# Router with stationary weight columns, and filler products ahead of the next batch's projections

## What was changed

Three things are done. The router keeps the nine weight columns stationary and streams 512 tokens past them: four wide products give nine rows of logits in `ps[0]`, VectorE copies these to SBUF, and four small products with the identity turn them to token order in `ps[1]`. Its place moves: ahead of the next batch's `dt_projection(2, 3)`, with a down product ahead of `dt_projection(0, 1)`, and the turning behind another down product. In `between(0)` alone, 64 filler products stand ahead of `x_projection` and 20 behind it. VectorE's softplus is cut in two around the copy.

```diff
@@ -249,6 +249,7 @@
         mbuf = sb("mbuf", [P, 4, L])
         th, act_a = mbuf[:, 0, :], mbuf[:, 1, :]
         gated = mbuf[:, 0:2, :]
+        logit_row = mbuf[:, 0, :]
         hfs = mbuf[:, 2:4, :]
         hf = hfs[:, 0, :]
         hhi = sb("hhi", [P, 2, L], F16)
@@ -275,7 +276,7 @@
 
         names = """consts conv_in win_in const_dve const_act const_dve2 ids_ok
             ctx_in xn_in xt_in bn_stats bn_aggr ln1 rstd_ok shift_ok z_ok tz_ok gate_ok inproj xp_ok conv tanh_u u_ok
-            xproj_ok xdbl_ok bc_stored dt_ok dtv_ok e1_ok ln_ok x_ok corr_ok delta_ok y_init
+            xproj_ok xdbl_ok bc_stored dt_ok dtv_ok e1_ok ln_ok x_ok logit_rows rows_ok corr_ok delta_ok y_init
             front_ok dbu_first dbu_ready da_n scan_n prod_ready y_pe
             yg x1_ok mean_ok xc_ok sq_ok var_ok ln2 rs_ok xnorm xh_ok xl_ok logits lg_ok top_ok topi_ok
             gap_ok e2_ok den_ok p1_ok tsg sgt_ok x1_ps x1tok_ok x16_ps x16_ok x16_stored
@@ -586,8 +587,15 @@
                                          start=(k == 0), stop=(k == KT - 1))
                     last.then_inc(s["inproj"], 1)
 
+            def keep_busy(bank, n):
+
+                for _ in range(n):
+                    pe.matmul(bank[:, 0:P], ones16[:], ones16[:], start=True, stop=True, skip_group_check=True)
+
             def x_projection(bb):
                 pe.wait_ge(s["xp_ok"], ET * bb + ET)
+                if bb == 1:
+                    keep_busy(ps_y[0], 64)
                 for e in range(ET):
                     pe.wait_ge(s["u_ok"], ET * bb + e + 1)
                     last = pe.matmul(ps_y[0][0:XD, :], xproj[:, e, :], du[:, e, :], start=(e == 0), stop=(e == ET - 1))
@@ -631,11 +639,16 @@
                 last.then_inc(s["var_ok"], 1)
 
             def router(bb):
-                pe.wait_ge(s["xnorm"], ET * (bb + 1))
+                for e in range(ET):
+                    pe.wait_ge(s["xnorm"], ET * bb + e + 1)
+                    last = pe.matmul(ps[0][0:R, :], rout[:, e, :], tb[:, e, :], start=(e == 0), stop=(e == ET - 1))
+                last.then_inc(s["logit_rows"], 1)
+
+            def logits_turned(bb):
+                pe.wait_ge(s["rows_ok"], bb + 1)
                 for t in range(ET):
-                    for e in range(ET):
-                        last = pe.matmul(ps[0][:, t * 16:t * 16 + R], tb[:, e, t * P:(t + 1) * P], rout[:, e, :],
-                                         start=(e == 0), stop=(e == ET - 1))
+                    last = pe.matmul(ps[1][:, t * 16:t * 16 + R], logit_row[0:R, t * P:(t + 1) * P], ident[0:R, 0:R],
+                                     start=True, stop=True, skip_group_check=True)
                 last.then_inc(s["logits"], 1)
 
             def turn(bb, t):
@@ -738,14 +751,20 @@
                 some_downs(1)
                 if ahead:
                     x_projection(bb + 1)
+                    if bb == 0:
+                        keep_busy(ps_y[1], 20)
+                    some_downs(1)
                     dt_projection(bb + 1, (0, 1))
+                    router(bb)
+                    dt_projection(bb + 1, (2, 3))
                     some_downs(1)
-                    dt_projection(bb + 1, (2, 3))
-                    router(bb)
+                    logits_turned(bb)
                     some_downs(CH)
                 else:
                     some_downs(2)
                     router(bb)
+                    some_downs(1)
+                    logits_turned(bb)
                     for t in range(ET):
                         turn(bb, t)
                         some_downs(2)
@@ -843,16 +862,11 @@
                 if not opening:
                     expert_down(i - 1, 1 - slot, expert_of(i - 1), not (isinstance(i, int) and i <= 2))
 
-            def keep_busy(n):
-
-                for _ in range(n):
-                    pe.matmul(ps[1][:, 0:P], ones16[:], ones16[:], start=True, stop=True)
-
             pe.wait_ge(s["const_dve"], 5)
-            keep_busy(40)
+            keep_busy(ps[1], 40)
             pe.wait_ge(s["win_in"], 16)
             in_projection(0, range(ET))
-            keep_busy(60)
+            keep_busy(ps[1], 60)
             pe.wait_ge(s["consts"], NCONST)
             pe.wait_ge(s["const_dve"], 5)
             pe.matmul(ps[0][:, 0:P], ones16[:], tri[:], start=True, stop=True).then_inc(s["row_ids"], 1)
@@ -1235,6 +1249,10 @@
                     ve.scalar_tensor_tensor(out=delta[:, e, :], in0=vt[:, e, :], scalar=0.0, in1=tmp_a[:, e, :],
                                             op0=ALU.max, op1=ALU.add)
                     ve.tensor_scalar(st[:, e // 2, e % 2, :], tmp_a[:, e, :], 1.0, 1.0, ALU.add, ALU.subtract).then_inc(s["x_ok"], 1)
+
+            def softplus_rest(bb):
+
+                n = ET * bb
                 for e in range(ET):
                     ve.wait_ge(s["x_ok"], n + e + 1)
                     ve.tensor_tensor(delta[:, e, :], delta[:, e, :], st[:, e // 2, e % 2, :], ALU.subtract).then_inc(s["corr_ok"], 1)
@@ -1325,10 +1343,15 @@
                 for e in range(ET):
                     ve.tensor_tensor(tb[:, e, :], tb[:, e, :], act_a, ALU.mult).then_inc(s["xnorm"], 1)
 
+            def keep_logits(bb):
+
+                ve.wait_ge(s["logit_rows"], bb + 1)
+                ve.tensor_copy(logit_row[0:R, :], ps[0][0:R, :]).then_inc(s["rows_ok"], 1)
+
             def route_logits(bb):
 
                 ve.wait_ge(s["logits"], bb + 1)
-                ve.tensor_copy(lg[:, :, 0:R], ps[0][:, 0:64].rearrange("p (t c) -> p t c", t=ET)[:, :, 0:R])\
+                ve.tensor_copy(lg[:, :, 0:R], ps[1][:, 0:64].rearrange("p (t c) -> p t c", t=ET)[:, :, 0:R])\
                     .then_inc(s["lg_ok"], 1)
 
             def route_top(bb):
@@ -1579,6 +1602,7 @@
             split_low(0)
             row_stats(0)
             softplus(0)
+            softplus_rest(0)
             ve.wait_ge(s["row_ids"], 1)
             ve.tensor_copy(row_id[:], ps[0][:, 0:P]).then_inc(s["ids_ok"], 1)
             softplus_end(0)
@@ -1612,6 +1636,9 @@
                 if ahead:
                     row_stats(bb + 1)
                     softplus(bb + 1)
+                keep_logits(bb)
+                if ahead:
+                    softplus_rest(bb + 1)
                 route_logits(bb)
                 if ahead:
                     softplus_end(bb + 1)
```

## The program it belongs to

```python
# 4 batches of 512 tokens of 512 channels
x = x + tanh(g_xattn) * mamba(ctx, layernorm(x))     # selective scan, state of 16 per channel
h = layernorm(x)                                      # per token
logits = h @ router_weight.T                          # 8 experts: 8 columns
gate = sigmoid(h @ shared_gate_w.T)                   # one more column: 9 in all
top_v, top_i = top_k(softmax(logits), 2)
out = experts(h, top_i, top_v) + gate * (silu(h @ sh_gate_w.T) * (h @ sh_up_w.T)) @ sh_down_w.T
x = x + tanh(g_ffn) * out

# mamba, ahead of its scan
u = silu(conv(in_proj @ ctx)); x_dbl = x_proj @ u     # 48 rows: dt, B, C
delta = softplus(dt_proj @ x_dbl[:16] + dt_b)
```

## Baseline

| What | Value |
|---|---|
| median of 3 runs | 1131.11 us |
| profiled execution's own time | 1126.64 us |
| its span | 1124.8 us |
| TensorE matmul busy | 1021.6 us (91%) |
| VectorE busy | 801.2 us (71%) |
| ScalarE busy | 597.2 us (53%) |
| chain that ended last, TensorE's share | 58% |
| the same chain, router line L637 | 2% |
| mean granted TensorE clock | 0.942 of full speed |

### One profiled run, no edit

The page is one execution under the profiler, slowest core; times in us unless marked ns, Lnnn a source line. Parts: engine busy times, 40 slices in busy tenths (PEclk is TensorE's granted clock), DMA queues, the critical chain, the costliest instruction groups (busy, mean ns, idle before and its releaser), DMA issues.

```text
span 1124.8 us, 13696 instructions
## 1 busy us (share of the span) xinstructions
PE 1021.6 (91%) x4434; PEld 501.7 (45%) x4435; DVE 801.2 (71%) x1059; ACT 597.2 (53%) x859; POOL 549.1 (49%) x273
## 2 busy tenths in 40 slices
PE   7497787799999999999999999888999899999995
PEld 4133232444444444444444443345444466666662
DVE  5898998789998678999868899931897322222221
ACT  3676555678774737777375876542336222222221
POOL 0297770468891147789026788610011244444442
PEclk8599998599999889999989999997999999999998
DMA  5455532443432335332235433242874587877773
GB/s 188 152 176 196 209 120 66 152 155 108 132 94 75 106 113 187 117 102 97 68 105 163 151 108 112 102 170 108 298 292 157 144 134 130 134 138 135 133 131 49
DMA packets 88225, 154.81 MB, mean 138 GB/s; under 512 B 47521, under 2 KB 48033, under 8 KB 87153
## 3 DMA queue, kind: packets, MB, share of 16 engines
q1 hardware_dynamic: 76848, 120.38, 34.2%
q0 software_dynamic: 11328, 33.82, 13.7%
HBM read 116.43 MB, written 27.53 MB: 128 GB/s over the span
## 4 chain that ended last, share of the span: by engine, by line
PE 58%; DVE 20%; issue 9%; ACT 7%; DMA 4%; SPq 0%; POOLq 0%; DVEq 0%; ACTq 0%
PE acc L802 13%; PE ps_gu L675 12%; DVE land L1285 10%; PE acc L616 9%; PE acc L697 7%; PE ps_gu L827 7%; PE ps L637 2%; DVE w L1292 2%; PE ps_gu L585 2%; DVE land L1209 2%; DMA down_split<-wdown 2%; PE ps_gu L601 1%; ACT L1023 1%; PE ps L624 1%; PE ps L816 1%
## 5 line engine op out<-in xcount | busy, mean ns | idle before, releaser
L1707 POOL TENSOR_TENSOR land<-land 128x1024 f32<-128x1024 f32 x124 | 382.9, 3092 | 190.6 <-DVE land L1269 99.5
L1285 DVE TENSOR_TENSOR_SCAN land<-ps,land 128x512 f32<-128x512 f32 x256 | 298.1, 1205 | 5.7 <-ACT ps L981 5.2
L981 ACT ACTIVATE ps<-land,amat 128x512 f32<-128x512 f32 x256 | 173.4, 687 | 144.9 <-DVE land L1285 144.5
L675 PE MATMUL ps_gu<-xh,wup 128*128 128x512 f16 x704 | 218.2, 379 | 12.7 <-ACT mbuf L1023 11.5
L616 PE MATMUL acc<-w,ident 128*128 128x512 f32 x384 | 185.9, 608 | 8.6 <-DVE w L1292 8.6
L802 PE MATMUL acc<-land,wup 128*128 x936 | 153.7, 315 | 3.9 <-issue 3.9
L675 PE MATMUL ps_gu<-xl,wup 128*128 128x512 f16 x352 | 133.6, 380 | 0.0
L1292 DVE TENSOR_TENSOR w<-land 128x1024 f32<-128x1024 f32 x96 | 129.5, 1349 | 4.5 <-PE acc L616 3.0
L675 PEld LDWEIGHTS ps_gu<-xh,wup 128*128 128x128 f16 x704 | 68.8, 98 | 117.1 <-issue 47.2
L1770 POOL DMA_INDIRECT out_rows<-wdown,listed x39 | 62.0, 1590 | 120.1 <-ACT wdown L1065 116.2
L802 PEld LDWEIGHTS acc<-land,wup 128*128 128x128 f16 x936 | 90.6, 98 | 54.3 <-issue 4.4
(11 more groups left out here) (207 smaller groups left out, 1387.3 us busy)
## 6 DMA issues: line engine op xcount, KB each, us to landing
land<-bc_dram SPq DMA_DIRECT2D x32, 1024.0 KB, 5.6
wup<-up_split SPq DMA_DIRECT2D x44, 512.0 KB, 3.4
w<-w_raw SPq DMA_DIRECT2D x11, 768.0 KB, 7.2
wdown<-down_split SPq DMA_DIRECT2D x32, 256.0 KB, 2.9
land<-x_up POOLq DMA_DIRECT2D x10, 704.0 KB, 6.6
up_split<-wup SPq DMA_DIRECT2D x11, 512.0 KB, 2.7
land<-x_nat SPq DMA_DIRECT2D x4, 1024.0 KB, 5.1
land<-x_t SPq DMA_DIRECT2D x4, 1024.0 KB, 7.4
```

The costliest lines, as they stand in the source:

```text
L675: last = pe.matmul(bank[:], wup[:, slot, at:at + P], rhs[:, k, :], start=(n == 0), stop=(n == UPS // 2 - 1), skip_group_check=True)
L981: act.activation(ps[n], delta[:, e, :], ACT.Exp, scale=amat[:, e, 2 * t + n:2 * t + n + 1])\
L1285: ve.tensor_tensor_scan(st[:, e % 2, n, :], ps[n], dbu[:, e % 2, n, :], 0.0, ALU.mult, ALU.add).then_inc(s["scan_n"], 1)
L1707: pool.tensor_tensor(dbu[:, e % 2, :, :], du[:, e:e + 1, :].broadcast_to([P, 2, L]), bc[:, t % 2, 0:2, :], ALU.mult).then_inc(s["dbu_ready ...
```

## Forecast, written ahead of the run

Between scans TensorE was taken to set the end, with VectorE waiting 4.30 us for its last down products; 4 + 4 (middle stages) + 5.5 (last) - 3 (between(0)) = 10.5 us off 1131.1 gave 1120.5 us, range 1109 to 1131.

## On the chip

Change in run time: -0.77%.

The changed kernel takes 1120.10 us (median of 11 runs, 1112.48 to 1122.05), the kernel before 1126.37 us in the runs beside it (median of 11, 1123.3 to 1134.32). The ratio is 0.9923, 95% interval 0.9897 to 0.9949: a gain of 0.8%, some 9 us by the ratio, 6.3 us by the medians.

The account below looks back on a forecast made before the run.

Parts of the forecast that it names:

- the sum: Whole kernel: 4 + 4 + 5.5 - 3 = 10.5 us off 1131.1 us.
- The main cause: Last stage: router need not wait for all four normed tiles; about 5.5 us of idle time and products go.
- between(0), the stage ahead of the second batch's scan: Router ahead of dt tiles 2 and 3 delays them 1.5 us at full clock, 6 at half; 3 us charged.
- the fillers win nothing: between(0): fillers speed the x projection, but ScalarE reaches its copy of those rows only at 195.98 us; no gain.
- 20 fillers do not span the gap: between(0): the 20 fillers behind the x projection do not fill the time until ScalarE's copy of its rows.
- The step that failed: between(1), between(2): TensorE's last down product 4 to 6 us earlier, VectorE's scans pass 4.30 us; 4 us off each.
- the slow case: Prediction's strongest slower outcome, 1136 us; there the turning products wait behind VectorE's whole softplus with TensorE idle.
- The turning and the copy: Router: VectorE's copy and the four turning products take about 1.5 us together, estimated from the narrow rows.
- The way to the other side: All stages: clock falls, turning waits behind softplus, late dt tiles cost 6, 2, 2 us; last gain mostly lost; 1136 us.

## Looking back

### Why the prediction was right or wrong

**The number.** I forecast 1120.5 us, by 10.5 us off a median of 1131.11 us of three runs (which gives 1120.6); the kernel took 1120.10 us. That the two meet is luck. Over 11 runs the kernel before has a median of 1126.37 us, so the start was 4.7 us too high, and the true fall is 6.3 us by the medians and some 9 us by the ratio of 0.9923, so the sum was 2 to 4 us too large. In the two traces the terms of the sum come to 5.3 us: 5.2 in the last stage and 3.7 in the two middle ones, less 3.6 in the first.

**The main cause: the last stage, right.** I said that the router behind the last scan need not wait for all four normed tiles (the layer norm's output, which VectorE makes tile by tile), and gains about 5.5 us. The stretch from the last mean products to the closing stage fell from 56.25 to 51.10 us. The new router in that stage alone took 1121.93 us, 5 us under the kernel before. The form with 8 wide records for 32 narrow ones is not by itself what gave it: with the wide products waiting for all four tiles again, TensorE idled 3.75 us instead of 0.87, the products took 6.24 us at a granted clock of 0.57 instead of 3.80 at 1.00, and the kernel took 1127.69 us, a ratio of 1.0012 to the kernel before. What paid is starting tile by tile: the granted clock was 1.00 behind the short idle time and 0.57 behind the long one. The gain is not 5 us in every trace: in the kernel without fillers, with the same last stage, TensorE idled 2.50 us, the products took 5.30 us at a clock of 0.68, and the stretch was 53.36 us.

**between(0), the stage ahead of the second batch's scan: right in kind, a little small.** I charged 3 us for putting the router ahead of the dt products of tiles 2 and 3; the trace shows 3.6 us (183.84 us from this stage's mean products to the next stage's, against 180.23). The router ran there in 6.27 us at a clock of 0.57, ScalarE idled 5.47 us for the dt products, and the first scan came 5.0 us late, of which the scan behind regained 1.4. Moving the router into the gap ahead of the dt products brought the stretch to 179.77 us and the kernel to 1115.84 us. That the fillers win nothing was right: without them the stretch is the same 183.84 us and the kernel takes 1120.80 us. That 20 fillers do not span the gap was right too: with 80 the router, in its place ahead of those tiles, kept the upper clock, with 3.60 us at 1.00, and the stretch was 180.61 us. So most of the 3.6 us is the low clock, and the order alone costs 0.4 us.

**The step that failed: 4 us off for each of between(1) and between(2),** the stages ahead of the third and fourth batch's scans. The trace shows 3.5 us in the first and 0.2 us in the second, 3.7 where the sum had 8. In five traces of kernels with the new middle stages the two together save between 3.7 and 6.3 us, never 8. Two things were missed. I let through what VectorE waits for the last down products, and carried its 4.30 us from `between(1)` over to `between(2)`, where the trace of before has 2.47:

```profile
598.27 2.73 DVE L1383 SCALAR_TENSOR_TENSOR x1tok<-acc,sgt,x1tok 128x512 f32<-128x512 f32 x4 [2.47 <-PE acc L697]
```

So by that reasoning 6.8 us was the most that the two could give. And I took this wait as if it would go whole. In the changed kernel VectorE still waits 0.51 and 1.96 us, so that 4.3 of the 6.8 us went, near the 3.7 us that the stretches show. Ahead of that TensorE waits 2.58 us for VectorE's copy of the logits, which stands behind a whole softplus, and the down products behind run slowly, 24 records in 7.04 us at a clock of 0.76 and in 7.56 us at 0.70, where the kernel before has 5.34 us at 1.00. I had put that wait only into the slow case.

But the wait of 2.58 us is not by itself what limits. With the router of `between(0)` moved into the gap TensorE waited 2.58 us in both middle stages all the same, yet the down products behind ran at the upper clock, 24 records in 5.35 us at 1.00, VectorE waited for none of them, and the two stages saved 6.3 us. And with the copy moved ahead the wait was gone and the down products ran in 5.35 us at 1.00, but the kernel still took 1120.44 us: VectorE then finished its own two scans later than TensorE its down products, TensorE waited 5.27 us for VectorE's residual sum, and the next scan began at a clock of 0.75, where it was 0.82 in the changed kernel. So there the gain was turned into idle time behind VectorE, and part of it perhaps into clock. How much each of the two takes is not settled: the stretches of the middle stages scatter by 2 us and more between traces whose code there is the same.

**The turning and the copy.** I estimated 1.5 us for both. The copy took 0.67 us, the turning products 1.05 us at a clock of 1.00 and 1.87 at 0.50, so 1.7 to 2.5 us; no part of the outcome hangs on it.

**The way to the other side,** a slower kernel at 1136 us, did not come about: it needed the last stage's gain to be mostly lost, and that was the gain that held. Two of its terms did show: TensorE waited for the copy behind softplus, and dt tiles 2 and 3 of `between(0)` came 6.2 us later behind the mean products. Its 1136 us does not follow from its terms: losses of 6, 2 and 2 us on 1131 us give 1141 with the last stage's gain lost.

### What to carry to other kernels

When products wait for several tiles of one producer, wait tile by tile in the order in which they come: here this one wait was worth all of the last stage's 5 us, idle time and clock together, while fewer records alone were worth nothing in that stage. Put work that nobody waits for into a gap that exists, not ahead of what another engine waits for, and fill a gap to its end or not at all: with 20 fillers the stretch was 183.84 us, as with none, and the router ran at a clock of 0.57; with 80 it was 180.61 us, and the router ran at 1.00. Before counting an engine's earlier finish as gain, look for the engine that it waits for next, in each repetition of the stage and not in one alone.

### What the runs showed of the hardware

**The length of a wait alone does not tell the clock behind it.** These are granted clocks of the 9.6 us behind TensorE's wait for VectorE's `finish`. With the early copy the down products of `between(1)`, from 390.92 to 404.10 us, ran at a clock of 1.00; TensorE later waited 5.27 us, and the clock was 0.75. In the changed kernel it was 0.82 behind 2.14 us in the scan of batch 2, and 1.00 behind 2.14 us in that of batch 3. With the router in the gap it was 1.00 behind 3.09 us, and 0.82 behind 3.12 us.

**At the same granted clock the wide router was no shorter than the narrow one.** The narrow one of `between(1)` took 6.27 us in the kernel before, in a stretch at 0.57:

```profile
385.00:391.40 6.40, 6.40 (x34) 6.23 (x34) 4.65 (x9) 6.37 (x10) 0.00 (x0) 0.57 0.45 181
```

The wide one of `between(0)` took 6.27 us at 0.57 too. Length times clock is 3.5 to 3.6 us for the narrow router (7.00 us at 0.50, 6.27 at 0.57, 5.55 at 0.64) and 3.6 us for the wide one (6.27 at 0.57, 3.60 at 1.00). So the narrow products would take about 3.5 us at the upper clock, as an estimate from these; they were not seen there. By this estimate what the routers gained is the clock. In `between(1)` the narrow router ran at 0.57 without idle time ahead of it, right behind dt products at the upper clock (1.98 us at 1.00), and the wide one ran at 1.00. Whether the wide form kept the clock up there, or the down product put into the idle time ahead, was not tested apart.
